# Four of ten lookup tables enter the first turn's lookups as raw fp32, and the low parts are subtracted from a copy of the raw rows in PSUM

**Trace summary.** One profiled execution on the slowest core, in us unless ns is written; L12 is line 12 of the kernel. 1 busy time (PEld: TensorE's weight loads), 2 busy tenths in 40 slices (PEclk: granted clock), 3 DMA queues, 4 the chain that ended last, 5 costly groups with the idle time before them and its releaser, 6 DMA issues.

```text
span 383.4 us, 14123 instructions
## 1 busy us (share of the span) xinstructions
PE 337.1 (88%) x6176; PEld 312.0 (81%) x6176; DVE 251.8 (66%) x191; ACT 187.9 (49%) x327; POOL 252.1 (66%) x263
## 2 busy tenths in 40 slices
PE   0758758798999998999989999999999999999667
PEld 0758647798979987898979997998889997999465
DVE  2989773997439792797539792897379763963310
ACT  2466433366344743466434743475345643465322
POOL 2878877777777777777777777777777777700000
PEclk9969988899899999999999999999999999999959
DMA  6982533225233423234233433334233523210000
GB/s 245 396 243 70 166 126 104 74 81 151 62 97 101 112 89 84 80 90 144 64 90 99 117 82 103 83 93 122 68 96 90 147 58 94 75 27 9 21 13 0
DMA packets 22819, 38.96 MB, mean 102 GB/s; under 512 B 6920, under 2 KB 11664, under 8 KB 22800
## 3 DMA queue, kind: packets, MB, share of 16 engines
q1 hardware_dynamic: 14316, 21.24, 17.3%
q0 software_dynamic: 8192, 16.79, 16.6%
q10 hardware_dynamic: 292, 0.67, 0.5%
HBM read 35.52 MB, written 0.01 MB: 93 GB/s over the span
## 4 chain that ended last, share of the span: by engine, by line
PE 79%; issue 6%; DVE 5%; DMA 4%; ACT 2%; SPq 2%; ACTq 1%
PE psT L285 18%; PE psT L286 17%; PE psG L318 15%; PE psM L346 7%; PE psM L334 5%; PE psM L335 4%; PE psM L339 4%; DMA ids<-lookup_ids 4%; PE psT L299 4%; PE psG L299 3%; DVE onehot L428 3%; PE psM L354 2%; DVE table_low L453 1%; SPq L169 1%; ACT gsb L546 1%
## 5 line engine op out<-in xcount | busy, mean ns | idle before, releaser
L267 POOL DMA_INDIRECT rows<-tbl,idx x256 | 251.3, 982 | 83.9 <-issue 76.5
L428 DVE TENSOR_TENSOR onehot<-psI,row_number 128x2048 fp32r<-128x2048 f32 x80 | 178.6, 2282 | 36.2 <-ACT psI L509 22.1
L285 PE MATMUL psT<-onehot,table_high 128*128 128x256 f32 x640 | 162.7, 293 | 20.8 <-DVE table_low L453 12.3
L286 PE MATMUL psT<-onehot,table_low 128*128 128x256 f32 x640 | 159.7, 289 | 0.0
L285 PEld LDWEIGHTS psT<-onehot,table_high 128*128 128x128 f32 x640 | 126.7, 198 | 24.8 <-issue 18.1
L286 PEld LDWEIGHTS psT<-onehot,table_low 128*128 128x128 f32 x640 | 126.9, 198 | 0.0
L527 ACT ACTIVATE vecT<-psT 128x256 f32<-128x256 f32 x80 | 55.6, 698 | 67.3 <-PE psT L286 64.9
L318 PE MATMUL psG<-vecT 128*27 128x27 f32 x4096 | 59.3, 195 | 15.8 <-issue 8.4
L409 DVE COPY gsb<-psG 27x432 f32<-27x432 f32 x64 | 38.8, 606 | 51.0 <-PE psG L318 45.5
L318 PEld LDWEIGHTS psG<-vecT 128*27 128x27 f32 x4096 | 48.3, 105 | 28.8 <-issue 25.4
L546 ACT ACTIVATE gsb<-psG 27x432 f32<-27x432 f32 x64 | 33.3, 521 | 54.7 <-PE psG L318 49.4
(11 more groups left out here) (28 smaller groups left out, 171.1 us busy)
## 6 DMA issues: line engine op xcount, KB each, us to landing
ids<-lookup_ids SPq DMA_DIRECT2D x40, 256.0 KB, 3.9
rows<-tbl,idx POOLq DMA_INDIRECT x256
stage<-tbl SPq DMA_DIRECT2D x7, 512.0 KB, 11.0
stage<-w_terms SPq DMA_DIRECT2D x5, 256.0 KB, 2.7
gsb<-tbl SPq DMA_DIRECT2D x2, 512.0 KB, 7.5
terms<-dense_t SPq DMA_DIRECT2D x8, 128.0 KB, 2.5
terms<-gsb SPq DMA_DIRECT2D x15, 39.0 KB
terms<-gsb SPq DMA_DIRECT2D x15, 36.0 KB
```

The costliest lines, as they stand in the source:

```text
L267: pool.indirect_dma_start(out=rows[b][:, s, :], out_offset=None, in_=table, in_offset=bass.IndirectOffsetOnAxis(ap=idx[:, 2 * turn + b, s: ...
L285: pe.matmul(o, table_high[u][:, k, :], hot, start=k == 0, stop=False)
L286: last = pe.matmul(o, table_low[u][:, k, :], hot, start=False, stop=k == BLOCKS - 1)
L428: dve.tensor_tensor(onehot[u % HOTS][:, :, :], psI[n][:, u % 2, :].unsqueeze(1).to_broadcast([P, BLOCKS, SPAN]), row_number[:, :].unsqueez ...
```

**Timings so far.**

| what | value |
|---|---|
| median of 3 runs | 384.8 us (384.4 to 385.14) |
| the profiled execution's own time | 385.19 us |
| its span in the profile | 383.4 us |
| granted TensorE clock, mean | 0.96 of full speed |
| busy: TensorE, VectorE, ScalarE, GpSimd | 337.1, 251.8, 187.9, 252.1 us |
| TensorE busy in 40 to 50, 50 to 60, 60 to 70 us | 6.03, 6.05, 8.46 us |
| TensorE busy in 90 to 130, 130 to 170 us | 37.90, 38.12 us |

**Task.**

```python
e = jnp.stack([tbl_0[ids[:, 0]], ..., tbl_25[ids[:, 25]]], axis=1)
combined = jnp.concatenate([dense[:, None, :], e], axis=1)          # 2048 x 27 x 128
interactions = jnp.einsum('bfd,bgd->bfg', combined, combined)
z = jnp.concatenate([dense, interactions[:, iu0, iu1]], axis=1)     # upper triangle
h = jnp.concatenate([z, dense], axis=1)
h = jnp.maximum(h @ W_top1 + b_top1, 0.0)                           # 512 wide
h = jnp.maximum(h @ W_top2 + b_top2, 0.0)                           # 256 wide
y = h @ W_top3
```

**Modification.** In the first turn the lookups of tables 0 to 3 multiply the raw fp32 rows with the one-hots, so they wait for the table's DMA alone. The split begins with table 4, goes on to 9, and then takes 0 to 3; the low parts of 0 to 3 are made after the first turn's last one-hots. Raw tables lie where the low parts go (`raw_table` and `table_low` share their place), so the subtraction cannot read them there: ScalarE first copies the raw rows into the two banks `psM` in PSUM (`raw_to_bank`), and VectorE subtracts from that copy. The raw weights have a place of their own for the first turn, are loaded early, and their high parts are made at the end of the first turn, their low parts among the one-hots of the second. The order of the loads on the SyncE queue changes with it. The rest of the kernel (turns 2 to 8) issues the same work as before.

```diff
+RAW = 4
+SPLIT_ORDER = list(range(RAW, LOOKUPS)) + list(range(RAW)) + list(range(LOOKUPS, ITEMS))
+SPLIT_AT = [SPLIT_ORDER.index(n) for n in range(ITEMS)]
...
+        with ExitStack() as early:
+            raw_table = [sbuf(f"raw_table{t}", [P, BLOCKS, D], stack=early) for t in range(LOOKUPS)]
         table_low = [sbuf(f"table_low{t}", [P, BLOCKS, D], f32r) for t in range(LOOKUPS)]
...
-        psM = [psum(f"psM{n}", [P, 512]) for n in range(2)]
+        psM = psum("psM", [P, 2, 512])
...
             load_ids(0, 1, True)
-            for n in range(2, LOOKUPS):
+            for n in range(2, 6):
                 load_table(sp, n)
             load_ids(0, 2)
+            load_table(sp, 6)
+            load_table(sp, 7)
+            load_ids(0, 3)
+            load_table(sp, 8)
+            load_table(sp, 9)
             load_dense(0)
+            for j in range(TERMS):
+                sp.dma_start(raw_w[:, j, :], w_terms[:, j, :]).then_inc(item_in[LOOKUPS + j], 16)
...
-                if first:
-                    pe.wait_ge(item_low, u + 1)
+                if first and u < RAW:
+                    pe.wait_ge(item_in[u], 16)
+                elif first:
+                    pe.wait_ge(item_low, SPLIT_AT[u] + 1)
...
+                    if first and u < RAW:
+                        last = pe.matmul(o, raw_table[u][:, k, :], hot.bitcast(fp32),
+                                         start=k == 0, stop=k == BLOCKS - 1)
+                        continue
                     pe.matmul(o, table_high[u][:, k, :], hot, start=k == 0, stop=False)
                     last = pe.matmul(o, table_low[u][:, k, :], hot, start=False, stop=k == BLOCKS - 1)
...
+            def low_table(n):
...
+                _, high, low = item(n)
+                dve.wait_ge(item_high, SPLIT_AT[n] + 1)
+                dve.wait_ge(raw_in_bank, SPLIT_AT[n] + 1)
+                dve.tensor_tensor(low.rearrange("p k d -> p (k d)"), psM[:, :, :].rearrange("p m n -> p (m n)"),
+                                  high.bitcast(fp32).rearrange("p k d -> p (k d)"), ALU.subtract).then_inc(item_low, 1)
...
-            for u in range(HOTS - 1):
+            for u in range(HOTS):
                 make_onehot(0, u, True)
-                low_item(u)
-            make_onehot(0, HOTS - 1, True)
             for u in range(HOTS, LOOKUPS):
-                low_item(u - 1)
+                if RAW + u - HOTS < LOOKUPS:
+                    low_table(RAW + u - HOTS)
+                else:
+                    add_w_dense()
                 make_onehot(0, u)
-            low_item(LOOKUPS - 1)
-            for u in range(HOTS):
-                make_onehot(1, u)
+            low_table(0)
+            low_table(1)
+            make_onehot(1, 0)
+            low_table(2)
+            make_onehot(1, 1)
             gram(0, 0, True)
+            low_table(3)
             for k in V_PACKS[1]:
                 pack(0, 1, k)
+            make_onehot(1, 2)
             gram(0, 1, True)
-            for n in range(LOOKUPS, ITEMS):
-                low_item(n)
-
-            def one_turn(turn, more):
+
+            def one_turn(turn, more, first=False):
                 for u in range(HOTS, LOOKUPS - 1):
                     make_onehot(turn, u)
+                    if first and u - HOTS < TERMS:
+                        low_weights(LOOKUPS + u - HOTS)
...
+            def raw_to_bank(n):
+
+                if SPLIT_AT[n]:
+                    act.wait_ge(item_low, SPLIT_AT[n])
+                else:
+                    act.wait_ge(item_in[n], 16)
+                act.activation(psM[:, :, :].rearrange("p m n -> p (m n)"), item(n)[0].rearrange("p k d -> p (k d)"),
+                               ACT.Copy).then_inc(raw_in_bank, 1)
...
             for u in range(MID):
                 move_lookup(0, u, True)
                 if u % 2 == 0 and u // 2 + 2 < COUPLES:
                     spread_ids(0, u // 2 + 2)
-                if 4 + u < LOOKUPS:
-                    high_item(4 + u)
+                n = SPLIT_ORDER[1 + u]
+                high_item(n)
+                if n >= RAW:
+                    raw_to_bank(n)
...
             gram(0, 1, True)
             for n in range(LOOKUPS, ITEMS):
                 high_item(n)
-            act.wait_ge(item_low, ITEMS)
```

More of the change, by code:

```diff
@@ L45 @@
 MID = LOOKUPS - 3
-GSB_ITEMS, W1_ITEMS = 3, 4
 ITEMS = LOOKUPS + TERMS
+RAW = 4
+SPLIT_ORDER = list(range(RAW, LOOKUPS)) + list(range(RAW)) + list(range(LOOKUPS, ITEMS))
+SPLIT_AT = [SPLIT_ORDER.index(n) for n in range(ITEMS)]
 def build(nc, dense_t, gather_ids, lookup_ids, gather_tables, lookup_tables, w_terms, b1, w2, b2, w3, out):
@@ L65, in sem @@
             return ctx.enter_context(nc.semaphore(name))
+        w1_high = sbuf("w1_high", [P, TERMS, HIDDEN1], f32r)
         with ExitStack() as early:
-            stage = sbuf("stage", [P, LOOKUPS - GSB_ITEMS, BLOCKS * D], stack=early)
-        w1_high = sbuf("w1_high", [P, TERMS, HIDDEN1], f32r)
+            raw_w = sbuf("raw_w", [P, TERMS + 1, HIDDEN1], stack=early)
         w1_low = sbuf("w1_low", [P, TERMS, HIDDEN1], f32r)
+        h1 = sbuf("h1", [P, CHUNKS1, SPAN])
         terms_high = sbuf("terms_high", [P, 2, TERMS, P], f32r)
         terms_low = sbuf("terms_low", [P, 2, TERMS, P], f32r)
-        h1 = sbuf("h1", [P, CHUNKS1, SPAN])
         h2 = sbuf("h2", [P, CHUNKS2, SPAN])
@@ L110, in build @@
         item_high = sem("item_high")
+        raw_in_bank = sem("raw_in_bank")
         item_low = sem("item_low")
@@ L152, in pack_bank @@
             return psT[k % 2] if b else psG[:, k % 2, :]
-        stage_end = stage[:, W1_ITEMS:, :].rearrange("p t n -> p (t n)")
-        gsb_flat = gsb[:, :, :].rearrange("p v s -> p (v s)")
         def item(n):
-            flat = "p k d -> p (k d)"
             if n < LOOKUPS:
-                raw = gsb_flat[:, n * 1024:(n + 1) * 1024] if n < GSB_ITEMS else stage[:, n - GSB_ITEMS, :]
-                return raw, table_high[n][:, :, :].rearrange(flat), table_low[n][:, :, :].rearrange(flat)
+                return raw_table[n][:, :, :], table_high[n][:, :, :], table_low[n][:, :, :]
             j = n - LOOKUPS
-            return stage_end[:, j * HIDDEN1:(j + 1) * HIDDEN1], w1_high[:, j, :], w1_low[:, j, :]
-        w_again = stage_end[:, TERMS * HIDDEN1:(TERMS + 1) * HIDDEN1]
+            return raw_w[:, j, :], w1_high[:, j, :], w1_low[:, j, :]
         def load_table(queue, n):
-            queue.dma_start(item(n)[0], lookup_tables[n]).then_inc(item_in[n], 16)
+            queue.dma_start(raw_table[n][:, :, :].rearrange("p k d -> p (k d)"), lookup_tables[n])\
+                 .then_inc(item_in[n], 16)
         def spread_triple(queue, b, t):
@@ L204, in _ @@
             load_ids(0, 1, True)
-            for n in range(2, LOOKUPS):
+            for n in range(2, 6):
                 load_table(sp, n)
             load_ids(0, 2)
+            load_table(sp, 6)
[3 more added lines that the diff above has]
+            load_table(sp, 9)
             load_dense(0)
+            for j in range(TERMS):
+                sp.dma_start(raw_w[:, j, :], w_terms[:, j, :]).then_inc(item_in[LOOKUPS + j], 16)
+            sp.dma_start(raw_w[:, TERMS, :], w_terms[:, TERMS, :]).then_inc(item_in[ITEMS - 1], 16)
+            load_ids(0, 4)
             sp.dma_start(w2s[:, :, :], w2.rearrange("(k p) n -> p k n", p=P)).then_inc(constants_in, 16)
@@ L212, in _ @@
             sp.dma_start(b2s[:, :], b2).then_inc(constants_in, 16)
-            load_ids(0, 3)
-            load_ids(0, 4)
             load_ids(1, 1)
             load_ids(1, 0)
[L218 to L222, removed]
             def ids_and_spreads(turn, more):
@@ L331, in layer1 @@
                 w = slice(c * P, (c + 1) * P)
-                o = psM[c % 2][:, 0:SPAN]
+                o = psM[:, c % 2, 0:SPAN]
                 for j in range(TERMS):
@@ L345, in layer2 @@
                 for k in chunks:
-                    last = pe.matmul(psM[c % 2][:, 0:SPAN], w2s[:, k, c * P:(c + 1) * P], h1[:, k, :],
+                    last = pe.matmul(psM[:, c % 2, 0:SPAN], w2s[:, k, c * P:(c + 1) * P], h1[:, k, :],
                                      start=k == 0, stop=k == CHUNKS1 - 1)
@@ L353, in layer3 @@
                     pe.wait_ge(mlp_moved, m * STEPS + CHUNKS1 + k + 1)
-                    last = pe.matmul(psM[0][0:1, 0:SPAN], w3s[:, k:k + 1], h2[:, k, :],
+                    last = pe.matmul(psM[0:1, 0, 0:SPAN], w3s[:, k:k + 1], h2[:, k, :],
                                      start=k == 0, stop=k == CHUNKS2 - 1)
@@ L377, in _ @@
             gram(1)
+            pe.wait_ge(item_low, LOOKUPS)
             FIRST, SECOND = range(CHUNKS1 // 2), range(CHUNKS1 // 2, CHUNKS1)
@@ L445, in gram, with add_w_dense, low_weights @@
                 last.then_inc(vector_gram, 1)
-            def low_item(n):
+            def add_w_dense():
+                dve.wait_ge(item_in[ITEMS - 1], 2 * 16)
```

(31 more changed lines are left out.)

**Effect.** The edit saved 0.8% of the run time.

The changed kernel takes 382.6 us (median of 20 runs, 380.43 to 384.71) against 385.27 us for the kernel before (median of 20 runs beside them). The ratio is 0.992, with a 95% interval of 0.9898 to 0.9943: 0.8% faster, about 3.1 us (0.008 times 385.27). The forecast was 379.0 us with a range of 376.2 to 382.2 us: the direction was right, the time lies just above the range, and the gain is about half of the 5.8 us that were forecast (384.8 less 379.0).

What follows compares the result with a forecast made beforehand. VectorE was taken to bound the first turn up to the first gram, TensorE the later turns, which keep the lead. 384.8 - 3.3 - 2.7 = 378.8 us; predicted 379.0 us, range 376.2 to 382.2 us.

Steps and rivals of the forecast that it cites:

- the passing on of the first term: First turn's second half: PSUM subtractions leave gathers at 0.94 us, so the first gram's 3.3 us lead passes on.
- the first term: Before the first gram: VectorE sheds four subtractions (4.6 us), gains one 0.7 us addition; less 0.7 us, about 3.3 us gained.
- The second term: Between first and second turn: some 4 us of weights' split leave, four 0.69 us low parts return; 2.7 us net.
- The raw lookups at a lowered clock: First turn: raw lookups take 6.8 us each, delaying the first gram some 8 us; end 387 us; slower given 0.06.
- The milder rival: First turn: PSUM subtractions stretch gathers as before, the first 3.3 us are lost; end near 382 us; no separate chance.

**Why the prediction was half right.**

**The cause of the gain.** The kernel is 0.8% faster (ratio 0.992), and the whole of it hangs on VectorE's subtractions no longer slowing GpSimd's gathers. Before, gathers that started beside a subtraction of two SBUF operands took up to 1.78 us instead of 0.94, and the first turn's 32nd gather started at 53.63 us; with the raw rows read from a PSUM copy every gather of the first turn takes 0.94 to 1.1 us and the 32nd starts at 46.60 us. With the subtraction put back to SBUF, all else as changed, TensorE waited 8.5 us for gathered rows in front of the second gram (the second of the first turn's two blocks of dot products) and the kernel took 1.002 times the time of the kernel before (interval 0.9985 to 1.0056). With the PSUM copy kept and all raw lookups taken out it took 0.9939 (0.9911 to 0.9967). So the gain needs the PSUM copy and does not need the raw lookups. The prediction had this mechanism right.

That the copy is enough by itself is not shown. In the kernel before, TensorE did not wait for rows in front of the second gram, since the first gram ended only at 53.69 us, behind a pause of 3.93 us inside it: gathers and first gram held it at about the same point; in the changed kernel, where the weights are loaded earlier, that pause is 1.44 us and the gram ends at 47.75 us. No run has the copy with the weights loaded late, so the two are not taken apart.

The Trainium skill, page "SBUF — State Buffer", section "SBUF: two separate sides", says that GpSimd and VectorE share a pair of SBUF ports, that a VectorE instruction with two SBUF inputs takes it only against a GpSimd instruction that reads SBUF, and that the other then waits. The gathers' row numbers (`idx`) lie in SBUF, so the condition can be met here, and the 1.78 and 0.94 us fit; the port itself shows in no trace.

**The cause of the shortfall.** The step that failed was the passing on of the first term: a lead of about 3.3 us at the first gram was to reach the second gram whole once the gathers were fast. The first gram did start 2.6 us sooner, and ended 5.9 us sooner. But the low parts of tables 0 to 3 were not gone, they were put behind the last one-hot on the same queue, in front of VectorE's moves of the first gram and its packs. The prediction took 4.6 us off one side and never booked them on the other, nor the 3.80 us in which VectorE there waits for ScalarE's copy to PSUM. The first gram was done at 47.75 us, its moves on VectorE began at 50.65 us, TensorE waited 2.13 us for a pack of ScalarE and 3.57 us for one of VectorE, and the second gram started only 0.9 us sooner than before (57.14 against 58.03 us): 0.9 us in place of 3.3. Putting two of the low parts and a one-hot of the second turn behind the gram's moves and the first pack, and ScalarE's last copy behind its packs, with nothing left out, brought the second gram to 52.45 us and the kernel to 0.985. Splitting all tables in front of their lookups, with no raw lookups, gave 0.9939 against 0.992: the raw lookups were worth nothing that can be measured, though they made up the first term of the sum.

**The second term** was the split of the weights: 4 us leave the gap between the turns, four low parts at 0.69 us come back, net 2.7 us. These figures give 1.2 us (4 less 2.8); the 2.7 does not follow from them. ScalarE's first move of the second turn did come 3.7 us sooner (70.84 to 67.13 us). But VectorE's one-hots could not start at once, since they wait for a buffer that the turn's first lookup frees (1.88 us of idle time), and then four subtractions stood among them. The last one-hot started 1.7 us sooner (85.41 to 83.75 us), of which 0.9 us was there at the second gram: the term was 0.8 us at that point and not 2.7. With the weights split in idle time of the first turn the last one-hot started at 81.45 us, and the kernel took 0.9856 of the time before, 2.5 us better than the change, though the intervals overlap.

**The rivals.** The raw lookups at a lowered clock, 6.8 us each, came about for one of four: the first took 6.3 us, with its records 0.43 us apart, the others 3.5 us each with records 0.215 us apart, 16.83 us in all. (The profile gives a granted clock of 1.00 from 8 to 40 us; the spacing shows that this doesn't hold for its first part.) The first gram started 2.6 us sooner all the same. The milder rival, PSUM subtractions that stretch the gathers as well, named about 382 us, which is near what was measured, but by another way: the gathers kept 0.94 us. A time that fits a rival doesn't show its mechanism.

**What stays open.** The leads that the profiles show, 0.9 us at the second gram and 0.8 us more in the second turn, make 1.7 us, and the runs say 3.1 us; where the rest arises was not isolated. A lead in the first turns isn't kept to the end as it stands, either: without raw lookups the last one-hot of the second turn starts 2.6 us sooner than in the changed kernel (81.20 against 83.75 us), and the kernel is no faster. With the subtraction from SBUF the second gram is 2.0 us later than in the changed kernel and the kernel 3.9 us slower; in the profiled execution part of the rest goes with a lower granted clock from 90 to 110 us (0.77 and 0.89 against 1.00), of which the cause was not tried.

**What to carry to other kernels.**

When work is moved away from a wait and not removed, find the place where it lands on the same queue and ask what stands behind it there: here four low parts left the first gram and held the second one, and the order alone brought the second gram 4.7 us forward and the kernel about 2.7 us. Two engines can hold the same step (here gathers and VectorE's queue), and then taking one away shows little until the other is gone as well. A copy on an engine with time to spare can pay for itself through a third engine: ScalarE is busy 9 us more in all and GpSimd 7.5 us less. But the copy is also a new wait for whoever reads it: VectorE stood idle for 3.80 us in front of one subtraction. And check a net figure against its own terms before it goes into a sum.

**What the runs showed of the hardware.**

A fp32 subtraction on VectorE takes the same time from PSUM as from SBUF (1.21 to 1.23 us for 128x1024), so VectorE pays nothing for the PSUM operand itself; it pays where it has to wait for the copy.

Whether a gather is stretched went with how far behind the subtraction it started. In the kernel before, nine of the ten subtractions of 128x1024 had a gather start 0.2 to 0.5 us behind them, and these gathers took 1.53 to 1.78 us. Beside the tenth (24.55 us) the gather started 0.03 us behind the subtraction and kept 0.94 us, while the subtraction took 1.29 us instead of 1.21. Where two subtractions stood back to back (subtraction from SBUF, 37.65 us), one gather took 2.92 us.

A lookup of 8 blocks took 3.5 us with raw fp32 operands (records 0.215 us apart, two for each matmul) and 1.9 us as a pair of fp32r products (records 0.12 us apart, one for each).

TensorE paused inside the first gram for reasons that the profile doesn't show ("issue"): 3.93 us in the kernel before, 1.44 us in the changed one, 1.16 to 1.84 us in the six others. In the kernel before the weights were loaded during that gram (the DMAs moved 222 GB/s from 40 to 50 us, against 83 GB/s in the changed kernel). What causes the pauses was not tried.

TensorE's clock fell to the lower of its two levels after such gaps and waits: the granted clock from 50 to 60 us, behind the waits in front of the second gram, was 0.83 before, 0.61 in the changed kernel and 0.55 with the subtraction from SBUF. The second gram's 256 matmuls took 6.6 us in the changed kernel (57.14 to 63.7 us), and 3.8 us at full clock in the second turn of the kernel before (at 108.12 us). Part of what a wait costs is paid behind it.
